# Stage ends without the drain of GpSimd's software transfers, in a graph, attention and expert layer

### What is the reference?

```
xn = _layernorm(x, axis=-1)
x = x + _L0_gnn_ref(xn, edge_index, W, b) + _L0_mix_ref(xn[None], w_qkv, w_proj, b_proj, proj_mat)[0]
x = x + _L0_ffn_ref(_layernorm(x, axis=-1)[None], gate_w, shared_..., routed_...)[0]
# gnn: h = xn @ W; out[dst] += h[src] * norm, self loops added
# mix: q', k' = random features of q, k; context = k'^T v; out = (q' context / q' k_sum) @ w_proj.T + b_proj
# ffn: top 2 of 8 experts by softmax, swiglu, weighted sum + mean of 2 shared experts
```

### What was edited?

All seven stages get the form of the block whose end does not drain GpSimd's software transfers: the other engines end with a plain drain, and the engines meet in a barrier made of semaphores alone. Nothing else is changed. The same line is edited in `norm_and_projections`, `keys`, `adjacency`, `graph`, `queries`, `mix` and `experts`:

```
-        block = ctx.enter_context(nc.Block())
+        block = ctx.enter_context(nc.Block(no_gpsimd_drain=True))
```

### What did one profiled run look like?

How to read it: one execution, slowest core, us unless ns; L and a number is a source line. 1 busy time by engine, 2 the same in 40 slices (tenths; PEclk the granted TensorE clock), 3 DMA queues, 4 the chain that set the end, 5 groups by cost and what they waited for, 6 DMA issues and landing times. The chain is left out here.

```text
span 1552.7 us, 24863 instructions
## 1 busy us (share of the span) xinstructions
PE 1341.0 (86%) x8828; PEld 1267.8 (82%) x8828; DVE 818.1 (53%) x1508; ACT 624.9 (40%) x1222; POOL 544.0 (35%) x378
## 2 busy tenths in 40 slices
PE   6999979993488859979984598999998999999993
PEld 6899967883466649978874597999998999999993
DVE  7870018872599973227874455233234555555641
ACT  3222137760588840117774123212023444444430
POOL 0037768785000006011211000107002666666753
PEclk9999988996699979989997799999999999999997
DMA  5533333223200030002534511102235777878763
GB/s 206 231 129 96 110 82 68 55 65 122 116 1 0 1 122 1 0 34 54 132 89 110 179 51 62 63 1 70 87 109 193 235 234 232 246 239 243 237 161 59
DMA packets 58937, 175.63 MB, mean 113 GB/s; under 512 B 27751, under 2 KB 34461, under 8 KB 49643
## 3 DMA queue, kind: packets, MB, share of 16 engines
q1 hardware_dynamic: 44299, 135.86, 26.0%
q0 software_dynamic: 14560, 38.69, 10.8%
HBM read 128.75 MB, written 45.57 MB: 112 GB/s over the span
## 5 line engine op out<-in xcount | busy, mean ns | idle before, releaser
L102 PE MATMUL bank<-room 128*128 128x256 f32 (+2 forms) x1092 | 316.4, 290 | 33.4 <-DVE mix_lo L1758 28.0
L103 PE MATMUL bank<-att_lo,room 128*128 128x256 f32 (+1 forms) x972 | 274.4, 282 | 0.0
L102 PEld LDWEIGHTS bank<-room 128*128 128x128 f32 (+1 forms) x1092 | 207.8, 190 | 34.6 <-DVE mix_lo L1758 28.7
L116 POOL DMA_INDIRECT edges<-set_pair,set_row x160 | 208.8, 1305 | 55.6 <-issue 46.5
L103 PEld LDWEIGHTS bank<-att_lo,room 128*128 128x128 f32 x972 | 185.2, 191 | 0.0
L2001 POOL TENSOR_TENSOR lo_d<-raw_d,room 128x2304 fp32r<-128x2304 f32 x19 | 109.5, 5764 | 160.9 <-ACT room L2152 160.9
L104 PE MATMUL bank<-room,lo_g 128*128 128x256 f32 (+1 forms) x486 | 137.8, 283 | 0.0
L104 PE MATMUL bank<-room,lo_u 128*128 128x256 f32 (+1 forms) x486 | 136.6, 281 | 0.0
L102 PE MATMUL bank<-room,unit_h_hi 128*128 128x384 f32 (+1 forms) x324 | 115.6, 357 | 13.2 <-POOL lo_d L2001 8.1
L104 PE MATMUL bank<-room,unit_h_lo 128*128 128x384 f32 (+1 forms) x324 | 110.8, 342 | 0.0
L103 PE MATMUL bank<-lo_d,unit_h_hi 128*128 128x384 f32 (+1 forms) x324 | 110.8, 342 | 0.0
(11 more groups left out here) (317 smaller groups left out, 3586.4 us busy)
## 6 DMA issues: line engine op xcount, KB each, us to landing
raw_d<-in_experts SPq DMA_DIRECT2D x19, 1152.0 KB, 5.2
staging<-in_experts SPq DMA_DIRECT2D x19, 1152.0 KB, 6.6
raw_u<-in_experts SPq DMA_DIRECT2D x19, 1152.0 KB, 6.5
xn<-room SPq DMA_DIRECT2D x2, 3750.0 KB, 14.9
qk<-stage SPq DMA_DIRECT2D x4, 1875.0 KB
room<-xn POOLq DMA_DIRECT2D x2, 3750.0 KB, 16.4
staging<-in_w_pieces SPq DMA_DIRECT2D x6, 1152.0 KB, 7.8
att_raw<-o_f SPq DMA_DIRECT2D x30, 128.9 KB
```

The lines of the kernel that those rows point to most:

```text
L102: pe.matmul(out, a_hi, b_hi, start=(k == 0), stop=False)
L103: pe.matmul(out, a_hi, b_lo, start=False, stop=False)
L116: pool.indirect_dma_start(m["edges"], bass.IndirectOffsetOnAxis(ap=row[:, u:u + 1], axis=0), pair[:, u, :], None).then_inc(m["scattered"][ ...
```

### What were the times without the change?

| | us |
|---|---|
| median of three runs | 1553.4 (1552.79 to 1553.43) |
| the profiled execution, its own time | 1554.46 |
| its span in the trace | 1552.7 |
| TensorE busy | 1341.0 (86%) |
| GpSimd busy | 544.0 (35%) |
| software transfers (of GpSimd), share of the 16 DMA engines' span | 10.8% |
| share of TensorE in the chain that ended last | 31% |

### Faster or slower?

The kernel now needs 1.2% less time.

The kernel after takes 1533.96 us (1533.1 to 1534.1, four runs) beside 1553.1 us of before: ratio 0.9876, 95% interval 0.9859 to 0.9893, faster by 19.1 us. The profiled execution took 1533.1 us (1554.46 before) and its span is 1531.4 us, 21.3 us shorter. Leaving out the drains and semaphores of the stage ends, every engine executes the same instructions in the same order as before, so only the waits differ.

The account below looks back on a forecast made before the run. The prediction took waits for GpSimd's software transfers at stage ends as what the change removes: about 8 us at keys, 2.5 at the first stage, perhaps 1 at the program's end, about 11.5 in sum; 1542 us, range 1536 to 1549.

Parts of the forecast that it names:

- the main mechanism: End of keys: the old end held all engines until GpSimd's second reload landed, 20.5 us after its issue.
- the term for the program's end: Program's end: GpSimd's last instruction ends at 1542.6 of 1552.7 us; a cheaper end gives perhaps 1 us.
- The term for keys: End of keys: first groups start near 400 instead of 403.2 (3 us) and the 5.2 us gap closes: about 8 us.
- the 3 us allowed: Start of adjacency: 3 us more for the loads that now share the DMA engines with the reload TensorE needs.
- One step: End of keys: without the drain the barrier falls near 378, after GpSimd's last issue ending at 376.9 us.
- The term for the first stage end: First stage end: of GpSimd's 4.10 us standing, 2.5 us come back and pass on through keys.
- The other ends: Stage ends with no GpSimd transfer in flight or long finished ones: next to nothing expected.
- The forecast's way to a slower end: Whole kernel: overlap gives nothing and each of seven semaphore barriers costs 1 us more: 1560 us; slower 0.03.

### Why was the prediction right in direction and too small?

The forecast was 1542 us, with a range of 1536 to 1549; measured were 1533.96, 2 us below the range, and 1531.45 the second time. The direction and the main mechanism were right, the sizes of three terms were not. The forecast's sum, 11.5 us, falls 9.8 short of the 21.3 us by which the spans of the two traces differ: 4.7 of that lie in the term for the program's end, 2.3 in the one for keys, 2.0 in the one for the first stage, and 0.8 in the long stretch behind.

**The main cause** is the end of keys, where GpSimd issues the two reloads of the normalised input and the old stage end held all engines until they had landed. It is worth 10 of the 19 us: with the new end in keys alone the kernel took 1542.69 us beside 1552.67. That it is the landing, and neither the drain as such nor GpSimd's queue, is shown by two runs. With all new ends and a plain semaphore wait of GpSimd for the landing, the kernel took 1542.46 us; with a wait only until GpSimd had executed its queue, 1531.5 us, as the changed kernel (1531.45 when measured again).

**The term for keys, about 8 us, was a little small; the stretch from the reload to the graph stage fell by 10.3.** It supposed that TensorE starts 3 us earlier and that the gap of 5.2 us behind its first products closes. Measured from the issue of the reload, TensorE started after 27.5 us before and after 23.1 after, 4.4 us sooner, and the gap closed. The reload, with loads now beside it, landed 2 us later after its issue (22.5 us against 20.5), within the 3 us allowed; over all kernels it was 20.4 to 20.5 us where nothing ran beside it and 20.9 to 24.2 where loads did. One step was wrong without harm: the barrier was expected after GpSimd's last issue, near 378. In fact the new end does not wait until GpSimd's queued instructions are executed; ScalarE began adjacency at 365.36 while GpSimd was sending until 372.4.

**The term for the first stage end, 2.5 us, was little more than half of what came, 4.5.** The old end held GpSimd for 4.10 us there, and 0.41 us remain. The forecast gave no reason for keeping back the rest. With the old end put back there alone the kernel took 1536.08 us; keys began at 222.89 instead of 218.64 and issued its reload at 375.60 instead of 371.19. That GpSimd's row of transfers bounds keys, so that the gain passes on, held. What held GpSimd there was most likely the landing of its scattered edge rows: in three traces the drain ended 0.9 to 1.0 us behind their last packet, whether GpSimd's last instruction had ended 3.5 or 4.7 us before. No run separates this from a time of the drain's own.

**The term for the program's end, "perhaps 1 us", is the step that failed.** The forecast reckoned that a drain costs the landing that it waits for, and little where nothing is in flight. The last stage ends with GpSimd's own wait for its last addition, yet the span went on for 11.64 us from the start of that addition before, and for 5.95 after: 5.7 us. With only this old end put back the kernel took 1537.94 us, the tail was 11.4 us, and its last 5 us show no transfer and no busy engine, but a drain of GpSimd of 5.70 us. The trace before had the same, the drain in the view of line L1908 and the empty stretch in its windows after the last transfer (columns: start and end, length, busy us of PE, PEld, DVE, ACT and POOL, the clock's share, the DMA share, GB/s):

```profile
L1908 POOLq DRAIN  x1: 5698/5698/5698, 1546.8 to 1546.8; - x1
```

```profile
1544.00:1546.00 2.00, 0.00 (x0) 0.00 (x0) 0.00 (x0) 0.00 (x0) 0.00 (x0) 0.50 0.86 164
1546.00:1548.00 2.00, 0.00 (x0) 0.00 (x0) 0.00 (x0) 0.00 (x0) 0.00 (x0) 0.50 0.01 2
1548.00:1550.00 2.00, 0.00 (x0) 0.00 (x0) 0.00 (x0) 0.00 (x0) 0.00 (x0) 0.50 0.00 0
1550.00:1552.00 2.00, 0.00 (x0) 0.00 (x0) 0.00 (x0) 0.00 (x0) 0.00 (x0) 0.50 0.00 0
```

The last addition had landed by about 1546.5 (1541.06 and the 5.4 us that its forerunners took), and 6 us followed in which nothing but the drain ran. The forecast looked at when GpSimd's last instruction ended, and neither at when its transfer landed nor at the record of the drain, which gives the price outright.

**The other ends**, put at next to nothing, were right: with the old end in adjacency, graph, queries and mix the kernel took 1530.23 us. The forecast's way to a slower end, no gain from the overlap and seven barriers dearer by 1 us each, fails by the measured time, and for the barriers by the same run: VectorE waits 2.33 us at the end of adjacency with the old form and 2.39 with the new.

The measured parts, 10.3 for keys, 4.5 for the first stage and 5.7 for the last, make 20.5 of the 21.3 us between the traces; the remaining 0.8 lies in the long stretch from the graph stage on, where kernels alike in it spread by 5 us.

### What carries over to other kernels?

A stage end that drains GpSimd's transfers waits for transfers that the next stage may not need yet; where their consumer has a semaphore of its own, the end need not wait. That condition is part of the change: in this kernel TensorE waits for the reload by `xn_back`, and adjacency waits for the edge rows by their own semaphores before it loads them; without such waits a stage could read before the data has landed. Look for the gain at ends where GpSimd is the last engine to arrive; at the four ends of this kernel where it is not, the drain was free. At the program's end, measure from the landing of the last transfer to the end of the span, and look up the drain in the view of the stage's line: what lies there is the price of the end itself.

### What was not expected of the hardware?

A drain of GpSimd with none of its transfers in flight took 5.7 us at the end of the program, in the three traces with the old end there (11.64, 11.4 and 11.6 us from the start of the last instruction to the end of the span, against 5.4 to 6.1 in the seven others). That is not the price of every such drain. In the kernel before, adjacency and mix also drain with no transfer of GpSimd's in flight, and there it took 0.63 and 0.04 us:

```profile
L643 POOLq DRAIN  x1: 632/632/632, 398.5 to 398.5; - x1
```

```profile
L1624 POOLq DRAIN  x1: 41/41/41, 864.6 to 864.6; - x1
```

One difference on record is that GpSimd had issued 89 software transfers since its last drain in the last stage, and none in those two; no run tests whether that is the reason. At the end of keys the drain ended 1.3 us after the reload had landed (398.1 against 396.8), and whether a price of its own ran off beside the transfer there is not shown.

The other engines were released while GpSimd still had about 6 us of queued transfers to issue: in the kernel after, GpSimd's sequencer had done its part of the barrier at the end of keys at 365.2, and GpSimd began the reloads at 371.19.

```profile
L942 POOLq EVENT_SEMAPHORE  x2: 17/17/17, 365.1 to 365.2; - x2
```

By the Trainium skill, Perfetto Trace Analysis, section "DMA Instruction — SWDGE (GPSIMD)", the sequencer is free to take its next instruction once the present one has been pushed into a wait queue. The trace agrees: a barrier that only GpSimd's instruction stream must reach falls before its queue is worked off. The same section of the Trainium skill says that the profile's end of a software transfer is the writing of its last descriptor, and not the end of its data movement. The trace before agrees with this too: the second reload has a busy time of 620 ns and lands 20.5 us after its issue.
